# Four gate/up jobs in the tail, one token tile there, context rest parts on VectorE

## The edit

The token tiles are cut otherwise: one block in the second tile and two in the last, where it was two and one, so that the tail has one tile to finish and of the one before it only the last stage of routing. Step 4 of u = 3 to 6 has no job any more; four jobs, one at each side of the last block's finish, stand in the tail. VectorE reads the block's output in PSUM itself and sorts it into numerators `own[:, 0]` and denominators `own[:, 1]`, and one swap product replaces two and a product with the identity. The rest part of each next context (blocks 2 to 7) is taken by VectorE at step 0, and no more by GpSimd. All down weights are loaded after the gate/up pieces.

```diff
 TOK = B * S
 TT = 2 * S
-TILES = ((0, S), (S, TT), (S + TT, TT), (S + 2 * TT, TT), (S + 3 * TT, S))
+TILES = ((0, S), (S, S), (TT, TT), (2 * TT, TT), (3 * TT, TT))
 NT = len(TILES)
-LAST_OF = (0, 2, 4, 6, 7)
-FIRST = S + TT
-REST = TOK - FIRST
+LAST_OF = (0, 1, 3, 5, 7)
 E, TOPK, F = 64, 6, 96
 NG, TOPG = 8, 4
...
 
-JOB_STEPS_OF = {2: (4, 5), 3: (0, 4, 5), 4: (0, 4, 5), 5: (0, 4, 5), 6: (0, 4, 5), 7: (0, 4, 5)}
+JOB_STEPS_OF = {2: (4, 5), 3: (0, 5), 4: (0, 5), 5: (0, 5), 6: (0, 5), 7: (0, 4, 5), B: (0, 5, 0, 5)}
 LIMIT = 10000.0
 ONES = 1.0 + 1e-8
 EXP_MIN, EXP_MAX = 1.9287498479639178e-22, 5.184705528587072e21
...
-        QUERIES = (slice(0, S), slice(S, FIRST), slice(FIRST, FIRST + TT), slice(FIRST + TT, TOK))
-        QUERIES_OF = (0, 1, 1, 2, 2, 3, 3, 3)
+        QUERIES = (slice(0, S), slice(S, TT), slice(TT, 2 * TT), slice(2 * TT, TOK))
+        QUERIES_OF = (0, 1, 2, 2, 3, 3, 3, 3)
...
-            loads += [(job_steps[JOBS - RAW + wd_slot(p)], 1, (load_down, p)) for p in range(2)]
             loads += [((b - 3, 3 + k), 0, (load_head, b, k)) for b in range(2, B) for k in range(KH)]
...
-            for p in (2, 3, 6, 7, 4, 5):
+            for p in (2, 3, 4, 5, 1, 0, 6, 7):
                 load_down(p)
...
-                    if hc == 0 and u + 1 < B:
-                        context_lo(u + 1)
                     if u == 1 and hc == 0:
...
-            token_roots(NT - 2, False)
             token_roots(NT - 1, True)
             token_roots(NT - 1, False)
...
-            def save_output(b):
-                act.wait_ge(pv_done, (b + 1) * TC)
-
-                after(act, aoT_ready, b - 1)
-                after(act, den_psum, b - 1)
-                nc.scalar.copy(o_sb[:, b % 2], o_psum).then_inc(o_saved, 1)
...
-            save_output(0)
             act.wait_ge(flag_ready, 1)
...
-                    if u > 1 and c == 0:
-                        save_output(u - 1)
...
-            save_output(B - 1)
+            gate_up_saved(JOBS - 3)
             silu_shared()
             for i in range(FIN):
                 silu_part(i)
+                if i < FIN - 1:
+                    gate_up_saved(JOBS - 2 + i)
             nc.scalar.activation(warm[:], ident[0:1, 0:1], ACT.Exp)
-            tokens_turned(NT - 2)
-            exp_logits(NT - 2)
             hidden_turned(0)
             tokens_turned(NT - 1)
...
+            def masked(i, y):
+                return side_sb[:, (i + y) % 2:(i + y) % 2 + 1]
+
+            def blocks_kept(dst, step):
+
+                for i in (1, 0):
+                    ins = nc.vector.tensor_scalar(dst[:, i], o_psum[:, 0], masked(i, 0), None, ALU.mult)
+                step(ins)
+                for i in (1, 0):
+                    ins = nc.vector.scalar_tensor_tensor(out=dst[:, i], in0=o_psum[:, 1], scalar=masked(i, 1), in1=dst[:, i],
+                                                         op0=ALU.mult, op1=ALU.add)
+                return ins
+
             def attention_output(b):
-
+                if b:
+                    dve.wait_ge(pv_done, (b + 1) * TC)
+                    for i in (1, 0):
+                        ins = nc.vector.scalar_tensor_tensor(out=own[:, i], in0=o_psum[:, 0], scalar=masked(i, 0), in1=o_extra[:, b, i],
+                                                             op0=ALU.mult, op1=ALU.add)
+                    step(ins)
+                    for i in (1, 0):
+                        nc.vector.scalar_tensor_tensor(out=own[:, i], in0=o_psum[:, 1], scalar=masked(i, 1), in1=own[:, i],
+                                                       op0=ALU.mult, op1=ALU.add).then_inc((o_saved, den_ready)[i], 1)
+                else:
+                    dve.wait_ge(o_saved, 1)
+                    nc.vector.tensor_tensor(own[:], own[:], o_extra[:, 0], ALU.add).then_inc(den_ready, 1)
                 dve.wait_ge(o_saved, b + 1)
-                step(nc.vector.scalar_tensor_tensor(out=own[:], in0=o_sb[:, b % 2, 0], scalar=side_sb[:, 0:1], in1=o_extra[:, b, 0],
-                                                    op0=ALU.mult, op1=ALU.add))
-                step(nc.vector.scalar_tensor_tensor(out=own[:], in0=o_sb[:, b % 2, 1], scalar=side_sb[:, 1:2], in1=own[:],
-                                                    op0=ALU.mult, op1=ALU.add))
+                dve.wait_ge(den_ready, b + 1)
                 dve.wait_ge(den_psum, b + 1)
                 nc.vector.reciprocal(rden[:], den_bank).then_inc(den_read, 1)
                 dve.wait_ge(den_read, b + 1)
-                nc.vector.tensor_tensor(aoT[:, :, b * S:(b + 1) * S], own[:].rearrange("p (j s) -> p j s", j=KH),
+                nc.vector.tensor_tensor(aoT[:, :, b * S:(b + 1) * S], own[:, 0].rearrange("p (j s) -> p j s", j=KH),
                                         rden[:].rearrange("p (j s) -> p j s", j=KH), ALU.mult).then_inc(aoT_ready, 1)
...
+                if hc == 0 and v < B:
+                    dve.wait_ge(cT_hi_ready, v + 1)
+                    nc.vector.tensor_tensor(cT_lo[:, v % 2], ctx_tail[:, v % TAILS], cT_hi[:, v % 2].bitcast(F32), ALU.subtract
+                                            ).then_inc(cT_ready, 1)
                 if hc == 0:
...
+                    dve.wait_ge(pv_done, TC)
+                    blocks_kept(own, step).then_inc(o_saved, 1)
...
+            route(NT - 2, 2)
             attention_output(B - 1)
-            token_first(NT - 2)
             dve.wait_ge(silu_ready, 1)
             nc.vector.tensor_tensor(sh_gu[:, 0], sh_gu[:, 0], sh_gu[:, 1], ALU.mult).then_inc(hid_ready, 1)
             token_delta(NT - 1)
-            token_second(NT - 2)
             token_moments(NT - 1)
             hidden_part(0)
             token_first(NT - 1)
             hidden_part(1)
             token_second(NT - 1)
-            route(NT - 2, 0)
             hidden_part(2)
-            route(NT - 2, 1)
             hidden_part(3)
-            route(NT - 2, 2)
             for stage in range(3):
                 route(NT - 1, stage)
...
-            def swap_products(out, extra):
-
-                for y in range(2):
-                    ins = mm(den_bank, swap_sb[:, y], out[:, y], start=(y == 0), stop=(y == 1 and extra is None))
-                if extra is not None:
-                    ins = mm(den_bank, ident[:], extra[:, 1], start=False, stop=True)
-                return ins
...
             def denominators(b):
-                pe.wait_ge(o_saved, b + 1)
+                pe.wait_ge(den_ready, b + 1)
                 token_bank_next(den_read, b + 1)
-                swap_products(o_sb[:, b % 2], o_extra[:, b]).then_inc(den_psum, 1)
+                mm(den_bank, swap_sb[:], own[:, 1], start=True, stop=True).then_inc(den_psum, 1)
...
-                if t == NT - 2:
-
-                    pe.wait_ge(o_saved, B)
-                else:
-                    token_bank_next(neg_ready, t + 1)
...
+            gate_up(JOBS - 3)
             denominators(B - 1)
+            gate_up(JOBS - 2)
             project_output(NT - 1)
-            turn_tokens(NT - 2)
-            logits(NT - 2)
+            gate_up(JOBS - 1)
+            gate_up(JOBS)
...
-                pe.wait_ge(neg_ready, NT - 1)
+                pe.wait_ge(o_saved, B)
...
-    swap = np.stack([(at[:, None] == at + HD) * first[None], (at[:, None] == at - HD) * (1 - first[None])], axis=1).astype(np.float32)
+    swap = np.where(first[None] > 0, at[:, None] == at + HD, at[:, None] == at - HD).astype(np.float32)
```

More of the change, by code:

```diff
@@ L102, in build @@
         bv_cols = sb("bv_cols", [128, KH, TT])
-        swap_sb = sb("swap_sb", [128, 2, 128])
+        swap_sb = sb("swap_sb", [128, 128])
         bo_bc = sb("bo_bc", [TT, H])
@@ L130, in build @@
         room_b = sb("room_b", [128, 2 * NT * H])
-        room_c = sb("room_c", [128, 2 * KH * (TT + S)])
+        room_c = sb("room_c", [128, 4 * KH * TT])
         room_r = sb("room_r", [128, 4 * KH * KP], F32R)
@@ L153, in build @@
         g_ctx = room_b[:, 0:KH * KP].rearrange("p (k t) -> p k t", k=KH)
-        clean_a = room_c[:, 0:KH * (TT + S)].rearrange("p (j t) -> p j t", j=KH)
-        clean_m = room_c[:, KH * (TT + S):].bitcast(I32).rearrange("p (j t) -> p j t", j=KH)
+        clean_a = room_c[:, 0:2 * KH * TT].rearrange("p (j t) -> p j t", j=KH)
+        clean_m = room_c[:, 2 * KH * TT:].bitcast(I32).rearrange("p (j t) -> p j t", j=KH)
         cT_hi = place(room_r, 2 * KH * KP).rearrange("p (b k t) -> p b k t", b=2, k=KH)
@@ L171, in build @@
         p_sb = room_p[0:KC + 1, 0:3 * NH * S].rearrange("p (b r j x) -> p b r j x", b=3, r=ROW_TILES, j=KH)
-        o_sb = room_b[:, 1664:1664 + 4 * PR].rearrange("p (b y x) -> p b y x", b=2, y=2)
         o_extra = sb("o_extra", [128, B, 2, PR])
-        own = sb("own", [128, PR])
+        own = sb("own", [128, 2, PR])
         rden = sb("rden", [128, PR])
@@ L229, in build @@
         s_psum, exp_done, p_ready, pv_done, o_saved = (sem(n) for n in ("s_psum", "exp_done", "p_ready", "pv_done", "o_saved"))
```

(25 more changed lines are left out.)

## The program it belongs to

```python
def xattn(hidden, audio, mask, ...):          # B=8, S=56, T=1500, H=256, NH=16
    hs, at = nan_clean(hidden), nan_clean(audio)
    q, k, v = (nan_clean(proj(...)) for ...)  # y = x @ W.T + b
    scores = clip(q @ k.T / 4, -50, 50)
    scores = clip(where(mask > 0.5, scores, -10000), -50, 50)
    probs = softmax(scores)
    probs = probs / (probs.sum() + 1e-8)
    delta = rs * nan_clean((probs @ v) @ Wo.T + bo)
    return (delta - mean) / sqrt(var + 1e-5) * gamma + beta

def ffn(x, ...):                              # E=64, top 6, F=96, CAP=48
    scores = sigmoid(x @ gate_w)
    biased = scores + bias                    # best 4 of 8 groups, then best 6 experts
    topk_w = 2.5 * scores[picked] / sum
    h = silu(x_e @ w_gate[e]) * (x_e @ w_up[e])   # first CAP tokens of each expert
    y = sum(topk_w * (h @ w_down[e]))
    return y + silu(x @ ws_gate) * (x @ ws_up) @ ws_down

x = x + xattn(layernorm(x), ctx, mask, ...)
x = x + ffn(layernorm(x), ...)
```

## Where the time went without the edit

| | before |
|---|---|
| time, median of 3 runs | 187.37 us |
| the profiled execution's own time | 186.95 us |
| span on the slowest core (core 7) | 184.9 us |
| TensorE matmul busy | 146.8 us (79%) |
| VectorE busy | 113.5 us (61%) |
| ScalarE busy | 91.4 us (49%) |
| GpSimd busy | 33.7 us (18%) |

### Its profile

The page is one execution under the profiler, slowest core; times in us unless marked ns, Lnnn a source line. Parts: engine busy times, 40 slices in busy tenths (PEclk is TensorE's granted clock), DMA queues, the critical chain, the costliest instruction groups (busy, mean ns, idle before and its releaser), DMA issues. The chain is left out here.

```text
span 184.9 us, 4545 instructions; the slowest of 8 cores (181.5 to 184.9 us)
## 1 busy us (share of the span) xinstructions
PE 146.8 (79%) x1816; PEld 108.4 (59%) x1816; DVE 113.5 (61%) x348; ACT 91.4 (49%) x157; POOL 33.7 (18%) x39
## 2 busy tenths in 40 slices
PE   0648980699895699999998999998999434949990
PEld 0547860598664589578568568567564223815660
DVE  2864374502895991787673597494677898866100
ACT  2236744229349247756946946945453942510000
POOL 5331310200900420400420220132000212000000
PEclk9999998559999659999999999999999975675999
DMA  6891476999955411793698896393189997000000
GB/s 122 244 285 70 128 196 164 342 320 319 310 184 136 150 50 14 241 297 129 213 327 269 266 307 234 100 284 132 21 300 350 315 307 248 0 4 0 0 4 23
DMA packets 11166, 34.23 MB, mean 185 GB/s; under 512 B 2124, under 2 KB 5396, under 8 KB 11140
## 3 DMA queue, kind: packets, MB, share of 16 engines
q1 hardware_dynamic: 10294, 33.84, 58.6%
q10 hardware_dynamic: 846, 0.05, 0.4%
HBM read 33.83 MB, written 0.06 MB: 183 GB/s over the span
## 5 line engine op out<-in xcount | busy, mean ns | idle before, releaser
L542 ACT ACTIVATE room_p<-PS,sc_bias,sc_scale 125x896 f32<-125x896 f32 (+1 forms) x24 | 26.3, 1097 | 9.6 <-PE PS L1165 9.4
L1147 PE MATMUL PS<-room_r,room_w 128*128 128x376 f32 x96 | 24.0, 395 | 4.4 <-DVE room_r L944 2.6
L1156 PE MATMUL PS<-room_w,room_r 128*125 128x256 f32 (+1 forms) x144 | 23.8, 316 | 0.0
L1147 PEld LDWEIGHTS PS<-room_r,room_w 128*128 128x128 f32 x96 | 18.9, 222 | 8.0 <-issue 4.9
L426 POOL TENSOR_TENSOR rstd<-var_eps,neg_half 112x1 f32<-112x1 f32 (+2 forms) x13 | 9.0, 692 | 77.7 <-DVE var_eps L786 77.7
L855 DVE TENSOR_SCALAR room_p<-room_p 125x896 f32<-125x896 f32 (+1 forms) x24 | 21.3, 897 | 3.0 <-ACT room_p L542 2.6
L1286 PE MATMUL PS<-w_raw,ownT 128*64 128x384 f32 x128 | 23.1, 495 | 0.0
L1156 PEld LDWEIGHTS PS<-room_w,room_r 128*125 128x125 f32 (+1 forms) x144 | 20.5, 210 | 1.5 <-issue 0.6
L1165 PE MATMUL PS<-q_bd,k_sb 32*125 32x112 f32 (+1 forms) x384 | 18.5, 310 | 2.4 <-issue 1.5
L522 ACT ACTIVATE room_x<-room_x 128x1125 f32<-128x1125 f32 x16 | 18.4, 1151 | 0.0
L834 DVE TENSOR_SCALAR room_x<-head_sum,keep 128x2 f32<-128x2 f32 x8 | 1.8, 228 | 26.4 <-ACT room_x L522 26.4
(11 more groups left out here) (148 smaller groups left out, 219.1 us busy)
## 6 DMA issues: line engine op xcount, KB each, us to landing
w_raw<-in_wgu SPq DMA_DIRECT2D x16, 768.0 KB, 8.8
room_x<-in_head SPq DMA_DIRECT2D x16, 562.5 KB, 5.3
w_raw<-in_wd SPq DMA_DIRECT2D x4, 768.0 KB, 8.2
room_x<-in_tail SPq DMA_DIRECT2D x8, 375.0 KB, 8.1
room_x<-in_wd SPq DMA_DIRECT2D x2, 768.0 KB, 9.3
room_p<-in_wd SPq DMA_DIRECT2D x2, 768.0 KB, 13.3
x_sb<-in_x SPq DMA_DIRECT2D x1, 448.0 KB, 10.0
room_a<-in_wq SPq DMA_DIRECT2D x1, 256.0 KB, 3.1
```

Source lines behind the costliest of these rows:

```text
L542: return nc.scalar.activation(p[0:rows].rearrange("p r j x -> p r (j x)"), score_banks(rows), ACT.Exp, bias=sc_bias[0:rows, b, chunk:chunk ...
L1147: ins = mm(PS[:, j, 0:KP], w, c, start=(i == 0), stop=(i == len(terms) - 1))
L1156: ins = mm(dst, x, w, start=(i == 0), stop=(i == len(terms) - 1))
```

## Expected

TensorE was taken to bound the loop, and VectorE's chain of token work, then the down products, the tail. From 187.4 us, 6 us off the loop and 4 us off the tail gave 177.4 us, range 173.0 to 182.5 us.

## Timing with the edit

The kernel now needs 10.7% more time.

The changed kernel takes 207.75 us (median of 4 runs, 206.30 to 208.89), the kernel before 187.81 us (187.23 to 190.56). The ratio is 1.107, with a 95% interval of 1.097 to 1.116. It is slower by about 20 us.

What follows compares the result with a forecast made beforehand.

Steps and rivals of the forecast that it cites:

- TensorE as the loop's bound, and 10.8 us of work taken off it: Loop: TensorE bounds it from about 80 us; four jobs (5.8 us) and swap and identity products (5 us) go.
- The wait for the output, counted by the length of four operations: Loop, before the denominators: TensorE waits for four VectorE operations, two of them added at about 0.33 us; 6 us gain remains.
- The rest part on VectorE: Loop, each next context: 1.78 us on GpSimd, estimated at 0.8 to 1 us on VectorE, counted against the gain.
- The tail: After the loop: 5.4 us off VectorE's chain, about 1.4 us of the four jobs added; 4 us gained.
- The down weights: Tail: all land behind the last pieces, yet in time, as down products start some 20 us after the loop's end.
- The way to a slower kernel: Loop: VectorE sets the pace, 1.5 us more waiting per block, 10.5 us over seven; about 189 us; slower: 0.05.
- The gain that was looked for in the loop: Loop: 6 us gained of 10.8 us less TensorE work, after VectorE's added operations, rest part and the denominators' wait.

## Review

### Why the prediction was wrong

The prediction was 177.4 us (173.0 to 182.5), with 0.91 for faster; the measured time is 207.75 us.

**The main cause.** TensorE's product for the denominators waits for VectorE's sorting of the block's output, and VectorE takes its list in order. At most block starts that list holds a wait for the head sum of a later block (5.5 us of idleness in the one that ends at 100 us), routing stages of a token tile or its normalisation, a clip, and now the rest part, all ahead of the sorting. TensorE was idle for 24.5 us in front of this product, against 3.6 us before: 3.3 to 5.0 us for each of the blocks 1 to 5, but 0.44 us for block 6, ahead of which neither a head sum nor a rest part stands. With nearly the same work in another order, ScalarE writing the head sum's column (some 1 us of VectorE's work in all) and the rest part taken behind the sorting, that idle time was 5.7 us and the kernel took 181.55 us. The sorting on VectorE put alone into the kernel before made it 211.8 us; taken back alone out of the changed kernel it left 186.9 us.

**TensorE as the loop's bound, and 10.8 us of work taken off it: right in kind, too large in size.** The four jobs left the loop and the three products became one. But in the changed kernel the bound was no longer TensorE's own work: it stood waiting for VectorE. In the reordered kernel TensorE's matmuls up to the last weighed values were busy for 114.9 us, where it was 120.5 us before: 5.6 us less, not 10.8 us. The new cut of the tiles also brings the turning and the logits of one more token tile from the tail into the loop; how much of the difference that is, wasn't separated.

**The wait for the output, counted by the length of four operations: this is the step that failed.** The prediction said that TensorE must wait for four VectorE operations of about 0.33 us, not one ScalarE copy, and that this, with the rest part, still leaves 6 us of gain in the loop. Their length was as estimated, two pairs of 0.57 us. What it left out is when VectorE gets to them. The page of before had the number: 26.4 us of idle VectorE in front of the head sum's line, released by ScalarE. It cost little as long as TensorE's product hung on ScalarE's copy and not on what stood behind it. The loop became 24.8 us longer, from 143.2 to 168.0 us at its end.

**The clock: not in the sum.** Behind the gaps of 3.3 to 5.0 us TensorE was granted the lower level of its clock, 1.2 GHz: after a gap of 4.45 us it read 0.52 of full from 105.2 to 108.6 us, and a job took 2.76 us instead of 1.45 us. Behind the gap of 0.44 us it stayed at 1.00 and a job took 1.51 us. The Trainium skill, "TensorE: Matmul & The Clock Gate", Part 1, says that the throttled state is the default and that activity releases it; this trace agrees, as the clock read 1.00 again from 108.6 to 112.0 us, behind a stretch in which TensorE was busy throughout. Over the whole span matmuls were busy for 153.3 us in the changed kernel and 142.1 us in the reordered one, with the same 1784 instructions, so 11 us are matmuls that ran longer; the idle time before the swap product differs by 19 us, and the spans by 27 us, as some other idle time is shorter.

**The rest part on VectorE: its length right, its trade too pessimistic.** It takes 0.93 us, within the 0.8 to 1 us of the estimate. The prediction counted it as a cost. With it put back on GpSimd the kernel took 211.4 us in its one run, 3.7 us more. TensorE's idle time before the denominators' product was 29.7 us there, and VectorE's clips averaged 832 ns, not 669 ns.

**The tail: right in its total, in part by luck.** From the last weighed values to the end it was 41.7 us and is 37.6 us, 4.1 us less, where 4 us were foreseen: 5.4 us off VectorE's chain, less 1.4 us for a job. About half of the 4.1 us comes from a faster TensorE clock, which the prediction didn't count. The down products take 10.6 us in the chain, against 11.5 us before, and the three groups of products just ahead of them 1.75 us, against 2.95 us, with the same counts. The granted clock read 0.50 over the three groups and 0.92 over the down products before, and 1.00 over both after. The other 2 us are what taking the work off VectorE's chain gave: with that chain shorter, 4.3 us of TensorE's turning of the hidden values stand in its place. The down weights come in time, as foreseen.

**The way to a slower kernel: right side, reason only in part, size wrong.** The prediction named VectorE as the pace of the loop, with 1.5 us more of waiting per block for the rest part and the denominators, and 189 us in all. The wait was for the denominators, but the head sum that it stands behind was not named, and the loop lost 3.5 us per block. It isn't the amount of VectorE's work: its busy time did not grow (113.5 and 113.2 us), as the 5.6 us of rest parts that it took over were made up for by operations that no longer ran beside GpSimd's, the clips above all (21.3 us, now 16.0 us).

**The gain that was looked for in the loop is only partly there.** With the order mended, the loop ends at 141.2 us, 2.0 us sooner than before, not 6 us, and the tail is 37.5 us. TensorE still has 5.7 us of idleness before the denominators' product (3.6 us before the change) and 4.8 us before the key products (4.4 us). What more holds it wasn't tried.

### What to carry to other kernels

Before a result is moved from one engine to another, look at what stands ahead of it in the new engine's list, its waits above all, and not only at how busy that engine is. A row with much idle time on an engine that isn't the bound is free only until a product of the bounding engine is hung behind it. When a stall appears, the order of the work is to be tried before the work is taken back: here a new order, with one small operation per block given to ScalarE, was worth 26 us.

### What the runs showed that was not expected

- VectorE's operations take longer beside GpSimd's rest part: a clip of 125x896 takes 0.63 us, but one that overlapped the 1.76 us of GpSimd took 2.59 us. A sum of 56x8 elements took 1.15 us, not 0.17 us, and ended with GpSimd's operation. The Trainium skill, "GPSIMD Engine Reference", Specifications, lists GpSimd's SBUF interfaces as shared with VectorE, with contention for instructions with two SBUF inputs or in a 2-port perf mode. The sum has two SBUF inputs, so this trace agrees; that the clip runs in such a mode no run here shows by itself. In the kernel before the clips averaged 897 ns and in the changed one 669 ns, 5.5 us over 24 of them.
- Two delays ahead of the same operation did not add up. With the rest part alone moved behind the sorting the kernel gained about 6 us, with the wait for the head sum alone taken away about 14.5 us, and with both 25.6 us. The surplus of 5 us is only just clear of the noise of the times, but TensorE's idle time before the denominators' product shows it too: it fell by 5.1 and 8.1 us alone, the second read from the slowest of four executions, and by 18.8 us together.
